# Loading the bounds' rows beside the queries, putting off VectorE's last parts, pacing GpSimd's splits, and moving staging, weight loads and low parts between queues and engines

## The chip, the cores and the metric

One core of one Trainium2 chip. The time is device microseconds (us) of one execution of the whole program. A kernel's time is the median over its runs.

## The reference

A transformer layer in float32 on x of 2 x 1024 tokens with 512 features: causal attention with rotary embedding (32 query heads, 8 key/value heads of 16), then layer normalization of x plus attention, then a mixture of experts (16 experts of 128 inner features, the best 2 per token, and a shared expert of 512), then layer normalization again.

```python
q, k, v = x @ Wq, x @ Wk, x @ Wv              # q and k turned by rotary embedding
probs = softmax(where(causal, q @ k.T / 4, -inf))
x = layernorm(x + (probs @ v) @ Wo)
shared = silu(g_s) * u_s @ shared_w_down.T    # g_s, u_s = split(x @ shared_w_gate_up.T)
w, e = top_k(softmax(x @ gate_w.T), 2)        # w divided by its sum
moe = sum over the two: w * (silu(x @ Wg[e]) * (x @ Wu[e])) @ Wd[e]
x = layernorm(x + moe + shared)
```

## The kernel before

Everything is written out by hand: each engine runs its own list, and semaphores tie the lists together. SP and ACT issue most DMAs, GpSimd the indirect ones. Float32 products that need accuracy are made of three reduced-precision products, so most operands have a high part (a copy in the narrow type) and a low part (operand minus high part).

**Projections** (`project_qkv`). Four chunks of 512 tokens, three sets each: set 0 holds keys and values, sets 1 and 2 the queries. PE multiplies, ACT squares, DVE multiplies by cos and sin (L279) and adds to `rot` (L291, L292), ACT makes the high and DVE the low part (L299), SP stores both (`store_set`, L131). From the squares come norms, which bound each row's scores; ACT copies and splits them (L199, L206), DVE finishes (L309), SP stores them to `m_s` (`store_norms`, L140). At chunk 2 SP loads queries and keys of groups 0 and 1 (`load_first`), at chunk 3 the bounds' rows of both (`load_norms`, L697), which are rows of the same `q_st`. DVE's smallest norms give `bound` and the flag `loose`; GpSimd writes `bound` into `k_st` (L397) for both parities. Every engine but ACT then loads `loose` and branches (`where_loose`); the body is not entered here.

**Attention** (`attend`). 16 groups (batch, key/value head) of 4 query heads; parity is g % 2. A group has 10 beats of two Exp units; PE scores a beat (L866) into a ring of three, ACT takes Exp (L758), DVE masks the diagonal tiles with `cap` in beats 0 to 2 and 7 to 9 (L846), PE weighs two beats later (L883). Scores of unit n wait for Exp n - 2. DVE copies sums out (L809); SP stages them as `o_c` (L736) and the denominators as `d_x` (L740), DVE inverts a pair of groups, SP spreads the inverses through memory (`spread_inverse`, L707, L709), and DVE divides (L825 to L831) beside later groups. GpSimd stages v (L764), builds `cap` (L774, L776), and splits `w_o` in four pieces as soon as it is loaded (L790, L792).

**After attention** (`transform`). PE projects 16 tiles (L1532); DVE adds x (L1357) and takes moments (L1312, L1317), ACT the square root (L1224) and the norm (L1168), PE transposes two tiles later (L1543), ACT and DVE split (L1179, L1335). The last pair's division is on GpSimd (`divide_last`, L1093 to L1097); projections of batch 1 wait for it (tile 8 for its first half, tile 12 for the second). DVE inverts the last pair behind tile 0's moments (L1363). ACT's queue loads the shared expert's weights, ACT splits them at tiles 1 to 8 (L1192), GpSimd makes the low parts (L1082, L1084). Then come logits, shared-expert units 0 to 7 (token chunk u // 4, slice u % 4), routing on DVE beside them, 47 expert tiles of 128 slots, and **the tail**: shared-expert units 8 to 15 on the late half, beside which GpSimd fetches the two result rows of each token (L1116) and makes the low parts (L1104), DVE adds them into `rows` (`weigh_in`, L1483), and the last normalization ends the program.

## Time and profile before

| | us |
|---|---|
| median of 3 runs | 745.38 (745.22 to 745.48) |
| the profiled execution | 747.8 |
| its span, first to last instruction | 746.0 |
| PE busy | 701.8 (94%) |
| ACT busy | 433.7 (58%) |
| DVE busy | 426.4 (57%) |
| GpSimd (POOL) busy | 177.5 (24%) |

The mean granted TensorE clock is 0.981 of 2.4 GHz. A timeline's row gives start and length of a group of instructions in us from the span's start; in brackets stands the idle time of the engine ahead of it, and what ended it. SPq and ACTq are the queues on which DMAs are issued: the length is that of the issuing, not of the transfer. A chain's row gives start, us, engine, tile and line. A row of groups gives count, busy us, mean ns, then idle us ahead and its releaser. A window's row gives its ends and length, busy us of PE, PEld, DVE, ACT and POOL, PE's granted clock, the DMA engines' busy share and GB/s. A row of DMA issues gives KB each and median us from issue to landing.

### The profile page before, as it was taken

The page shows a single profiled execution, that of the slowest core. Times are in us where ns is not written, and L with a number is a line of the kernel's source. Part 1 is how long each engine was busy: PE and PEld are TensorE (multiplying, and loading weights), DVE is VectorE, ACT ScalarE, POOL GpSimd, SP SyncE. Part 2 cuts the span into 40 slices and gives each one's busy share as a digit, 9 for nine tenths or more (in the row PEclk, how much of TensorE's full clock was granted, in tenths as well). Part 3 has the DMA queues.
Part 4 walks back from the last instruction along what each step waited for, and adds up shares of the span by engine and source line. Part 5 has one row for each costly group of instructions (what it writes and reads, how often), then busy time and mean ns, then how long its engine had stood idle before and what let it go on. Part 6 is the DMA issues. An engine that isn't in the chain of part 4 may idle for free.

```text
span 746.0 us, 12194 instructions
## 1 busy us (share of the span) xinstructions
PE 701.8 (94%) x4349; PEld 439.3 (59%) x4349; DVE 426.4 (57%) x762; ACT 433.7 (58%) x592; POOL 177.5 (24%) x174
## 2 busy tenths in 40 slices
PE   4999859999999999999979999998999999999993
PEld 3777613333333333333358888886777777778882
DVE  2999866454646564564647544572333333444986
ACT  3554449999999999999927443111222222321245
POOL 0534044000000000000008312144322333206881
PEclk9999959999999999999999999999999999999998
DMA  8145977465658675665383216009955555424574
GB/s 311 63 136 176 193 223 182 86 98 98 109 102 125 101 123 94 114 109 86 101 278 129 91 56 212 1 10 364 360 164 165 161 165 167 141 86 125 167 244 155
DMA packets 58284, 109.46 MB, mean 147 GB/s; under 512 B 11568, under 2 KB 23472, under 8 KB 58224
## 3 DMA queue, kind: packets, MB, share of 16 engines
q1 hardware_dynamic: 40864, 70.90, 39.1%
q0 software_dynamic: 6320, 20.71, 9.7%
q10 hardware_dynamic: 11040, 17.04, 6.4%
q8 instruction: 37, 0.61, 0.4%
q14 instruction: 23, 0.19, 0.1%
HBM read 72.19 MB, written 31.98 MB: 140 GB/s over the span
## 4 chain that ended last, share of the span: by engine, by line
PE 70%; issue 8%; ACT 8%; DVE 6%; SPq 4%; DMA 4%; POOL 0%; ACTq 0%; DVEq 0%
PE out_ps L883 13%; PE bank L1701 11%; PE ring L866 11%; PE bank L1572 11%; ACT prob L758 6%; PE bank L1711 5%; PE bank L1532 5%; PE bank L1617 5%; PE bank L1682 3%; PE acc L446 2%; DVE prod L279 2%; SPq L131 1%; DMA x_g<-x_scratch,table 1%; PE bank L1543 1%; DVE prob L846 1%
## 5 line engine op out<-in xcount | busy, mean ns | idle before, releaser
L758 ACT ACTIVATE prob<-ring 128x1024 f32<-128x1024 f32 (+1 forms) x320 | 266.5, 1022 | 3.6 <-PE ring L866 3.6
L883 PE MATMUL out_ps<-prob,v_st 128*32 128x512 f32 (+3 forms) x1536 | 158.6, 500 | 2.3 <-DVE prob L846 1.3
L866 PEld LDWEIGHTS ring<-q_st,k_st 64*128 64x128 f32 x768 | 66.6, 187 | 137.1 <-ACT prob L758 91.3
L866 PE MATMUL ring<-q_st,k_st 64*128 64x512 f32 (+3 forms) x768 | 131.3, 412 | 9.2 <-DMA q_st<-m_scratch 6.5
L846 DVE TENSOR_TENSOR prob<-prob,cap 128x256 f32<-128x256 f32 (+1 forms) x192 | 100.0, 539 | 68.3 <-ACT prob L758 66.7
L1701 PE MATMUL bank<-w_all,x_t 128*128 x376 | 91.7, 387 | 0.1
L1701 PEld LDWEIGHTS bank<-w_all,x_t 128*128 128x128 f32 x376 | 67.7, 190 | 9.3 <-issue 0.3
L1263 ACT ACTIVATE gate<-bank 128x128 f32<-128x128 f32 x47 | 13.0, 277 | 102.0 <-PE bank L1701 102.0
L1110 POOL DMA_INDIRECT x_g<-x_scratch,table x47 | 44.6, 950 | 97.5 <-PE bank L1682 95.8
L883 PEld LDWEIGHTS out_ps<-prob,v_st 128*32 128x32 f32 x1536 | 33.6, 108 | 42.5 <-issue 27.6
L1461 DVE TENSOR_TENSOR acts<-bank,gate 128x128 f32<-128x128 f32 x47 | 13.7, 292 | 77.8 <-ACT gate L1263 77.8
L764 POOL COPY v_st<-values 128x128 f32<-128x128 f32 x16 | 5.0, 311 | 212.5 <-PE out_ps L883 212.3
L446 PE MATMUL acc<-x_hi,w_hi 128*128 128x512 f32 x96 | 40.3, 419 | 10.8 <-DVE x_lo L266 10.8
L1711 PE MATMUL bank<-w_all,acts_t 128*128 x94 | 48.1, 593 | 0.5 <-DVE acts_t L1466 0.5
L1452 DVE COPY y<-bank 128x512 f32<-128x512 f32 x47 | 32.5, 692 | 13.1 <-PE bank L1711 13.1
L446 PE MATMUL acc<-x_hi,w_lo 128*128 128x512 f32 x96 | 38.3, 398 | 0.0
L446 PE MATMUL acc<-x_lo,w_hi 128*128 128x512 f32 x96 | 38.2, 398 | 0.0
L1116 POOL DMA_INDIRECT y_g<-y_scratch,slots x32 | 34.2, 1069 | 8.7 <-issue 8.6
L1682 PEld LDWEIGHTS bank<-ident,x_g 128*128 128x128 f32 x188 | 23.1, 141 | 22.0 <-issue 19.5
L1168 ACT ACTIVATE rows<-rows,offset,scale 128x512 f32<-128x512 f32 x32 | 25.1, 810 | 18.8 <-DVE offset L1325 16.9
L215 ACT ACTIVATE sq<-acc 128x1024 bf16<-128x1024 f32 (+1 forms) x12 | 12.2, 1020 | 36.7 <-PE acc L446 36.7
L1251 ACT ACTIVATE x_t<-bank 128x512 f32<-128x512 f32 x47 | 28.2, 599 | 9.2 <-issue 7.3
(224 smaller groups left out, 1128.5 us busy)
## 6 DMA issues: line engine op xcount, KB each, us to landing
y_scratch<-y ACTq DMA_DIRECT2D x47, 256.0 KB, 2.5
q_scratch<-parts SPq DMA_DIRECT2D x32, 256.0 KB, 3.5
q_st<-q_scratch SPq DMA_DIRECT2D x32, 256.0 KB
w_all<-in_w_gate_up SPq DMA_DIRECT2D x16, 512.0 KB, 8.9
k_st<-k_scratch SPq DMA_DIRECT2D x96, 64.0 KB
q_st<-q_scratch SPq DMA_DIRECT2D x32, 128.0 KB
rows<-in_x SPq DMA_DIRECT2D x4, 1024.0 KB, 9.7
o_c<-o_t SPq DMA_DIRECT2D x64, 64.0 KB, 3.8
```

Of the source, the lines that this page charges most:

```text
L446: last = nc.tensor.matmul(acc[s][:, half, :], a[:, k, j * P:(j + 1) * P], b[:, k, chunk_cols(n)], start=i == 0, stop=i == len(terms) - 1)
L758: nc.scalar.activation(prob_view(kt, j, a, b), score_view(ring[n % 3], kt, half, j), ACT.Exp, scale=SCALE).then_inc(expd, 1)
L846: nc.vector.tensor_tensor(diag, diag, cap[:].unsqueeze(1).to_broadcast([P, heads, P]), ALU.min).then_inc(masked, 1)
L866: last = nc.tensor.matmul(view[:, 2 * z + jj if j is None else z, :], k_st[parity][rows, kt * P:(kt + 1) * P], q_st[parity][rows, jj, a:b] ...
L883: last = nc.tensor.matmul(out_ps[VW * h:VW * (h + 1), a:b], v_st[g % 2][:, kt, :], prob_of(kt)[:, h, a - first_of(kt):b - first_of(kt)], s ...
L1110: nc.gpsimd.indirect_dma_start(x_g[tile % DEPTH][:], None, x_s[:], bass.IndirectOffsetOnAxis(ap=table[:, tile:tile + 1], axis=0)).then_inc ...
L1532: last = nc.tensor.matmul(wo_ps[t % 2][:], x[:, k, at:at + P], w[:, k, :], start=j == 0, stop=j == len(terms) - 1)
L1572: last = nc.tensor.matmul(pair_of_banks(u)[up][:], w[:, k, first_col:first_col + INTER], x[:, k, :], start=j == 0, stop=j == len(terms) - 1)
L1617: last = nc.tensor.matmul(sums_ps[t][:], x[:, t * P:(t + 1) * P], w[:], start=p == 0 and j == 0, stop=p == SHARED - 1 and j == 2)
L1682: last = nc.tensor.transpose(x_ps[tile % 2][:, k * P:(k + 1) * P], x_g[tile % DEPTH][:, k * P:(k + 1) * P], ident[:])
L1701: last = nc.tensor.matmul(gu_ps[b][:, 0:2 * INTER], x_t[b][:, k, :], w.rearrange("p e n -> p (e n)"), start=k == 0, stop=k == KC - 1)
L1711: nc.tensor.matmul(y_ps[b][:], acts_t[b][:], w_all[:, bass.ds(e, 1), GU:].rearrange("p e n -> p (e n)"), start=True, stop=True).then_inc(e ...
```

## The change

What it does, by place:

- Projections: SP stores a chunk's norms ahead of the next chunk's set 0; it loads the bounds' rows of parity 0 ahead of parity 1's queries, and those of parity 1 behind them. DVE takes the last norms' minimum ahead of the bounds. The last low parts, the last high part and the last norms' split go to DVE, behind the masks of beat 2 of group 0 (`last_parts`); ACT no longer splits the last norms. GpSimd builds `cap` first of all, stages v for groups 0 and 1 ahead of the bounds, and writes parity 1's bounds behind the branch.
- Attention: GpSimd splits one piece of `w_o` in each of groups 1 to 4, behind the weighing of key tile 1, and stages v there.
- Its end: ACT's queue stages the last denominators; ACT loads the square root's table ahead of that. SP spreads the last inverses ahead of loading x. GpSimd's queue loads the shared weights, behind the arrival of the inverses; ACT splits them at tiles 5 to 12. DVE inverts behind tile 0's scale and offset.
- Tail: the low parts of units 8 to 15 go from GpSimd to DVE; GpSimd fetches without a break; rows are added in other portions; tiles 7 to 11 are scaled at unit 14, and tiles 7 to 9 normed at unit 15.

**SP's queue at chunk 2**, before (m_scratch holds the norms, parts the split sets; q_st and k_st are what PE scores with):

```order
L131 DMA q_scratch<-parts 16x8x512 x4
L687 DMA q_st<-q_scratch 32x2x1024
L690 DMA k_st<-k_scratch 16x1024 x2
L691 DMA k_st<-k_scratch 16x1024
L692 DMA q_st<-q_scratch 16x2x1024
L131 DMA q_scratch<-parts 16x8x512 x4
L131 DMA k_scratch<-parts 8x8x512 x4
L697 DMA q_st<-m_scratch 2x2x1024 x4
```

and with the change:

```order
L131 DMA q_scratch<-parts 16x8x512 x4
L718 DMA q_st<-m_scratch 2x2x1024 x2
L708 DMA q_st<-q_scratch 32x2x1024
L711 DMA k_st<-k_scratch 16x1024 x2
L712 DMA k_st<-k_scratch 16x1024
L713 DMA q_st<-q_scratch 16x2x1024
```

The four loads from m_scratch have moved up past eight stores, two of them past a parity's queries too.

**GpSimd behind its last staging of v** (s_gu and s_dn are shared weights), with the change:

```order
L1114 DMA s_gu<-in_w_gate_up 128x4x256
L1115 DMA s_dn<-in_w_down 128x512
L1114 DMA s_gu<-in_w_gate_up 128x4x256
L1115 DMA s_dn<-in_w_down 128x512
L1131 TENSOR_TENSOR a_hi<-o_c,d_c 128x512
L1133 TENSOR_TENSOR o_c<-o_c,d_c 128x512
L1135 TENSOR_TENSOR a_lo<-o_c,a_hi 128x512
L1114 DMA s_gu<-in_w_gate_up 128x4x256
L1115 DMA s_dn<-in_w_down 128x512
```

Before, no load stood on GpSimd, and the division stood behind two slices' low parts.

**VectorE in the tail, units 14 and 15**, before:

```order
L1344 TENSOR_TENSOR late_act<-bank,late_gate 128x512
L1483 SCALAR_TENSOR_TENSOR rows<-y_g,weights,rows 128x512 x4
L1322 RECIPROCAL scale<-spread 128x5
L1328 SCALAR_TENSOR_TENSOR offset<-moments,scale 128x5
L1510 TENSOR_TENSOR rows<-rows,bank 128x512
```

and with the change:

```order
L1525 SCALAR_TENSOR_TENSOR rows<-y_g,weights,rows 128x512 x4
L1364 RECIPROCAL scale<-spread 128x5
L1370 SCALAR_TENSOR_TENSOR offset<-moments,scale 128x5
L1386 TENSOR_TENSOR late_act<-bank,late_gate 128x512
L1539 TENSOR_TENSOR late_act_lo<-late_act,late_act_hi 128x512
L1525 SCALAR_TENSOR_TENSOR rows<-y_g,weights,rows 128x512 x2
L1564 TENSOR_TENSOR rows<-rows,bank 128x512
```

The last low part is now VectorE's own, and the scale of five tiles stands ahead of the last product.

The diff, cut to its core:

```diff
@@ project_qkv: sync
         for n in range(CHUNKS):
+            if n >= 1:
+                store_norms(n - 1)
             store_set(n, 0)
-            if n >= 1:
-                if n == 3:
-                    sp.wait_ge(norm_stored, 2 * NORM_STORES * DMA)
-                    for parity in range(2):
-                        for z in range(2):
-                            load_norms(sp, z, parity, 0, parity)
-                store_norms(n - 1)
             if n == 2:
                 load_first(0)
             store_set(n, 1)
             if n == 2:
+                sp.wait_ge(norm_stored, 2 * NORM_STORES * DMA)
+                for z in range(2):
+                    load_norms(sp, z, 0, 0, 0)
                 load_first(1)
+                for z in range(2):
+                    load_norms(sp, z, 1, 0, 1)
             store_set(n, 2)
@@ project_qkv: scalar
-        norm_to_high(CHUNKS - 1)
@@ project_qkv: vector
         multiply_half(LAST, 0)
+        dve.wait_ge(normed, CHUNKS)
+        nc.vector.tensor_reduce(least[0:96, CHUNKS - 1:CHUNKS], norm[0:96, :], AX.X, ALU.min).then_inc(top_least, 1)
+        dve.wait_ge(top_least, 5)
+        nc.vector.tensor_reduce(least_row[0:96, :], least[0:96, :], AX.X, ALU.min).then_inc(top_least, 1)
         dve.wait_ge(top_turned, 2)
...
         turn(LAST)
-        make_low(LAST - 1)
+    def last_parts(dve, parts_done=(high, LAST + 1), norm_done=(norm_high, CHUNKS)):
+        before, last = (LAST - 1) % 2, LAST % 2
+        dve.wait_ge(high, LAST)
+        nc.vector.tensor_tensor(parts[:, SETS - 1, :, 1, :], rot[before][:], parts[:, SETS - 1, :, 0, :], ALU.subtract).then_inc(low, 1)
         dve.wait_ge(turned, LAST + 1)
         dve.wait_ge(stored[SETS], (CHUNKS - 1) * SET_STORES * DMA)
-        nc.vector.tensor_copy(parts[:, SETS, :, 0, :], rot[LAST % 2][:]).then_inc(high, 1)
-        make_low(LAST)
-        split_norms(CHUNKS - 1)
+        nc.vector.tensor_copy(parts[:, SETS, :, 0, :], rot[last][:]).then_inc(parts_done[0], 1)
+        dve.wait_ge(norm_stored, (CHUNKS - 1) * NORM_STORES * DMA)
+        nc.vector.tensor_copy(norm_hi[0:96], norm[0:96]).then_inc(norm_done[0], 1)
+        dve.wait_ge(*parts_done)
+        nc.vector.tensor_tensor(parts[:, SETS, :, 1, :], rot[last][:], parts[:, SETS, :, 0, :], ALU.subtract).then_inc(low, 1)
+        dve.wait_ge(*norm_done)
+        nc.vector.tensor_tensor(norm_lo[0:96], norm[0:96], norm_hi[0:96], ALU.subtract).then_inc(norm_low, 1)
@@ project_qkv: gpsimd
+        pool.wait_ge(projected, 3 * COLS)
+        pool.wait_ge(v_kept, 2)
+        stage_first(pool)
+        write_bound(pool, 0)
@@ attend: sync
-            for h in range(REP):
-                sp.dma_start(d_x[...], o_t[...]).then_inc(staged[g % 4], DMA)
+            if g < GROUPS - 1:
+                stage_sums(sp, g)
@@ attend: gpsimd
+        write_bound(pool, 1)
...
-        for k in range(KC):
-            nc.gpsimd.tensor_copy(wo_hi[:, k, :], wo_raw[:, k, :]).then_inc(wo_made, 1)
-            pool.wait_ge(wo_made, 2 * k + 1)
-            nc.gpsimd.tensor_tensor(wo_lo[:, k, :], wo_raw[:, k, :], wo_hi[:, k, :], ALU.subtract).then_inc(wo_made, 1)
-            pool.wait_ge(wo_made, 2 * k + 2)
         for g in range(2, GROUPS):
-            pool.wait_ge(weighed, (g - 1) * len(SEGS))
+            pool.wait_ge(weighed, (g - 1) * len(SEGS) + segs_until(1))
+            k = g - 2
+            if k < KC:
+                nc.gpsimd.tensor_copy(wo_hi[:, k, :], wo_raw[:, k, :]).then_inc(wo_made, 1)
+                pool.wait_ge(wo_made, 2 * k + 1)
+                nc.gpsimd.tensor_tensor(wo_lo[:, k, :], wo_raw[:, k, :], wo_hi[:, k, :], ALU.subtract).then_inc(wo_made, 1)
+                pool.wait_ge(wo_made, 2 * k + 2)
             pool.wait_ge(v_staged, g)
             stage_v(g)
@@ attend: vector
+                if g == 0 and beat == 2:
+                    last_parts(dve)
+                    nc.vector.tensor_tensor(fold[:], ident[:, 0:EXPERTS], ident[:, EXPERTS:2 * EXPERTS], ALU.add)
+                    nc.vector.memset(eps[:], 1e-5)
@@ transform: sync
             sp.wait_ge(*ended["weighed"])
+            spread_inverse(sp, LAST_PAIR)
             load_x(sp, 2)
             load_x(sp, 3)
-            spread_inverse(sp, LAST_PAIR)
@@ transform: gpsimd
+            pool.wait_ge(*ended["weighed"])
+            pool.wait_ge(inverse_in, (LAST_PAIR + 1) * DMA)
+            load_shared(0)
+            load_shared(1)
+            divide_last(0)
+            load_shared(2)
+            pool.wait_ge(*ended["divided"])
+            load_shared(3)
             shared_low(0)
+            divide_last(1)
             shared_low(1)
-            divide_last(0)
-            divide_last(1)
...
-            for u in range(HALF_CHUNKS * SHARED, CHUNKS * SHARED):
-                act_low(u)
...
+            for n in range(2 * T):
+                fetch(n)
@@ transform: scalar
-            act.wait_ge(*ended["weighed"])
-            act.wait_ge(*ended["divided"])
-            for p in range(SHARED):
-                load_shared(p)
+            nc.scalar.activation(spread[:, T - 1:T], eps[:, 0:1], ACT.Sqrt)
+            act.wait_ge(*ended["copied"])
+            stage_sums(act, GROUPS - 1)
...
-                if 1 <= t <= 2 * SHARED:
-                    shared_high((t - 1) // 2, (t - 1) % 2)
+                if 5 <= t < 5 + 2 * SHARED:
+                    shared_high((t - 5) // 2, (t - 5) % 2)
...
                 silu(u)
+                if u == late + 7:
+                    for t in range(FIRST_ROWS, 10):
+                        norm(t, T + 2)
                 act_to_high(u)
...
-            root_some(FIRST_ROWS, 12, T + 12)
-            for t in range(FIRST_ROWS, 12):
+                    root_some(FIRST_ROWS, 12, T + 12)
+            for t in range(10, 12):
                 norm(t, T + 2)
@@ transform: vector
                 average(t, t + 1)
+                if t >= 2:
+                    turned_to_low(t - 2)
+                scale_and_offset(t, t + 1, t + 1)
                 if t == 0:
...
-                if t >= 2:
-                    turned_to_low(t - 2)
-                scale_and_offset(t, t + 1, t + 1)
...
-            WEIGHED_BESIDE = [(), (0, 1), (2, 3), (4, 5, 6), (7,), (8, 9, 10), (11, 12, 13), (14, 15)]
+            WEIGHED_BESIDE = [(), (0, 1), (2, 3, 4), (5, 6), (7, 8), (9, 10, 11), (12, 13, 14), (15,)]
...
+                late_act_low(u)
+                for t in mine[0 if u in (late + 4, late + 7) else 1:]:
                     weigh_in(t)
```

## Rows read from the trace of the kernel before

**Rows 1.** The page, part 4: shares of the chain that ended last, by engine.
```profile
PE 70%; issue 8%; ACT 8%; DVE 6%; SPq 4%; DMA 4%; POOL 0%; ACTq 0%; DVEq 0%
```

**Rows 2.** Timeline of SP's queue: start us, us, engine, line, operation, tiles, count.
```profile
92.83 1.48 SPq L697 DMA_DIRECT2D q_st<-m_scratch  x4
```

**Rows 3.** Timeline of PE; brackets: idle before the group, and its releaser.
```profile
101.02 1.54 PE L866 MATMUL ring<-q_st,k_st 64*128 64x512 f32 x6 [6.46 <-DMA q_st<-m_scratch]
```

**Rows 4.** Timeline of ACT at attention's start.
```profile
102.30 0.63 ACT L206 ACTIVATE norm_hi<-norm 96x512 fp32r<-96x512 f32 x1 [8.65 <-DMA m_scratch<-norm_lo]
102.84 4.70 ACT L758 ACTIVATE prob<-ring 128x1024 f32<-128x1024 f32 x6
```

**Rows 5.** Timeline of DVE at attention's start.
```profile
94.94 1.20 DVE L279 TENSOR_TENSOR prod<-acc,sin_s 128x1024 f32<-128x1024 f32 x1
100.44 1.23 DVE L299 TENSOR_TENSOR parts<-rot,parts 128x1024 fp32r<-128x1024 f32 x1
105.36 0.18 DVE L833 TENSOR_TENSOR fold<-ident 128x16 f32<-128x16 f32 x1 [1.70 <-issue]
```

**Rows 6.** ACT's Exps: the page's group (part 5), then the timeline.
```profile
L758 ACT ACTIVATE prob<-ring 128x1024 f32<-128x1024 f32 (+1 forms) x320 | 266.5, 1022 | 3.6 <-PE ring L866 3.6
125.55 1.51 ACT L758 ACTIVATE prob<-ring 128x1024 f32<-128x1024 f32 x2 [0.70 <-PE ring L866]
128.07 24.98 ACT L758 ACTIVATE prob<-ring 128x1024 f32<-128x1024 f32 x29 [1.02 <-PE ring L866]
```

**Rows 7.** Masks L846 in all, in 117 to 127.2 alone, and GpSimd's timeline.
```profile
L846 DVE TENSOR_TENSOR prob<-prob,cap x192: 413/426/1760, 105.5 to 373.1; 128x256 f32<-128x256 f32 x128, 128x512 f32<-128x512 f32 x64
L846 DVE TENSOR_TENSOR prob<-prob,cap 128x256 f32<-128x256 f32 (+1 forms) x10 | 9.2, 990 | 4.8 <-ACT prob L758 4.8
117.41 1.28 POOL L792 TENSOR_TENSOR wo_lo<-wo_raw,wo_hi 128x512 fp32r<-128x512 f32 x1
```

**Rows 8.** Attention's end: timelines of DVE and PE, then the chain.
```profile
378.78 0.18 DVE L1317 BATCH_NORM_AGGREGATE moments<-stats 128x2 f32<-128x6 f32 x1
385.36 0.55 DVE L1363 RECIPROCAL d_x<-d_x 128x64 f32<-128x64 f32 x1 [6.40 <-DMA d_x<-o_t]
387.09 0.94 PE L1543 MATMUL bank<-ident,rows 128*128 128x128 f32 x4 [4.43 <-ACT rows L1168]
388.03 4.08 PE bank L1532 x12
392.54 2.76 PE bank L1532 x12
```

**Rows 9.** Windows at attention's end; DMA issues of the whole run.
```profile
384.00:386.00 2.00, 0.00 (x0) 0.00 (x0) 0.60 (x3) 0.00 (x0) 0.00 (x0) 1.00 1.07 369
s_dn<-in_w_down ACTq DMA_DIRECT2D x4, 256.0 KB, 8.6
```

**Rows 10.** Timeline of GpSimd at attention's start.
```profile
93.37 4.66 POOL L397 CAST k_st<-bound 3x1024 fp32r<-3x1024 f32 x4 [28.05 <-DVE bound L340]
```

**Rows 11.** Staging and spreading of pair 0: timelines of SP and DVE.
```profile
147.94 2.49 SPq L740 DMA_DIRECT2D d_x<-o_t  x4
151.62 0.55 DVE L815 RECIPROCAL d_x<-d_x 128x64 f32<-128x64 f32 x1 [3.76 <-DMA d_x<-o_t]
153.69 0.67 SPq L709 DMA_DIRECT2D d_c<-r_scratch  x1
163.89 0.69 DVE L825 TENSOR_TENSOR a_hi<-o_c,d_c 128x512 fp32r<-128x512 f32 x1 [1.60 <-DMA d_c<-r_scratch]
```

**Rows 12.** Tail: timelines of GpSimd, DVE, PE, DVE.
```profile
676.90 0.97 POOL L1116 DMA_INDIRECT y_g<-y_scratch,slots  x1
691.36 2.83 DVE L1483 SCALAR_TENSOR_TENSOR rows<-y_g,weights,rows 128x512 f32<-128x512 f32 x2
731.70 0.50 PE L1617 MATMUL bank<-s_dn_hi,late_act_hi 128*128 128x512 f32 x1 [0.65 <-POOL late_act_lo L1104]
737.17 0.16 DVE L1322 RECIPROCAL scale<-spread 128x1 f32<-128x1 f32 x1 [0.83 <-ACT spread L1272]
```

More of the change, by code:

```diff
@@ L709, in spread_inverse, with stage_sums @@
         eng.dma_start(d_c[pair % 2][:], r_s[pair].unsqueeze(1).to_broadcast([2 * REP, HEAD, SEQ])).then_inc(inverse_in, DMA)
+    def stage_sums(eng, g):
+        pair, at = g // 2, 64 * (g % 2)
+        for h in range(REP):
+            eng.dma_start(d_x[pair % 2][at + HEAD * h:at + HEAD * (h + 1), :], o_t[g % 2][VW * h + HEAD:VW * h + HEAD + 1, :]
+                          ).then_inc(staged[g % 4], DMA)
     def sync(sp, all_stored):
@@ L737, in sync @@
                              ).then_inc(staged[g % 4], DMA)
-            for h in range(REP):
-                sp.dma_start(d_x[pair % 2][at + HEAD * h:at + HEAD * (h + 1), :], o_t[parity][VW * h + HEAD:VW * h + HEAD + 1, :]
-                             ).then_inc(staged[g % 4], DMA)
+            if g < GROUPS - 1:
+                stage_sums(sp, g)
             if g % 2 and pair < LAST_PAIR:
@@ L1489, in _, with late_act_low @@
             dve.wait_ge(summed, HALF_CHUNKS * TILES)
-            WEIGHED_BESIDE = [(), (0, 1), (2, 3), (4, 5, 6), (7,), (8, 9, 10), (11, 12, 13), (14, 15)]
+            WEIGHED_BESIDE = [(), (0, 1), (2, 3, 4), (5, 6), (7, 8), (9, 10, 11), (12, 13, 14), (15,)]
+            def late_act_low(u):
+                _, act, high, low = acts_of(u)
+                dve.wait_ge(act_high, u + 1)
+                tt(low[u % 2][:], act[:], high[u % 2][:], ALU.subtract).then_inc(act_split, 1)
             for u in range(late, CHUNKS * SHARED):
+                mine = WEIGHED_BESIDE[u - late]
                 product(u)
@@ L1496, in _ @@
                     dve.wait_ge(summed, 3 * TILES)
-                if u == late + 5:
+                elif u == late + 5:
                     scale_and_offset(0, FIRST_ROWS, T + 1)
-                mine = WEIGHED_BESIDE[u - late]
-                for t in mine:
+                    weigh_in(mine[0])
+                elif mine and u < late + 7:
+                    weigh_in(mine[0])
+                late_act_low(u)
+                for t in mine[0 if u in (late + 4, late + 7) else 1:]:
                     weigh_in(t)
```

93 lines of the change are left out of this document (45 added, 48 removed).

## Prediction

> **What bounds it now.** I read the chain that ended last first: PE holds 70% of it, and "issue", DMA and SPq make up most of what no engine works through [rows 1]. So a change pays only where PE, or ACT in attention, stands still on that chain. Next I took the timelines by engine at the four places that the diff touches; each shows who waits and for what.
>
> *Attention's start.* PE starts the first score at 101.02, after 6.46 idle put down to the load of the bounds' rows, m_scratch to q_st [rows 3]. SP issued that load only at 92.83, behind the stores of three sets [rows 2]. ACT waits 8.65 for a store to land before it splits the last norms, and its first Exp starts at 102.84, 1.8 after the first score [rows 4]. VectorE writes the last parts (one of 1.23 is shown) and norms before it comes to its branch and first mask at 105.4 [rows 5].
>
> *Attention.* ACT's 320 Exps hold 266.5 us with 3.6 idle in all [rows 6]. Its last two idle stretches are 0.70 and 1.02, ahead of 125.55 and 128.07 [rows 6]; the other 1.88 lie before, while the pipeline fills. Ahead of the two, VectorE's masks take 990 ns on the mean instead of the median 426, since GpSimd splits w_o in those microseconds [rows 7]. After that attention is a chain of Exps and nothing else.
>
> *Attention's end.* VectorE stands 6.40 until the last sums d_x land, holding ACT's norm and PE's first transpose behind it: PE idles 4.43 and comes back at 1.2 GHz, so that its next twelve matmuls take 4.08 instead of 2.76 and four transposes 0.94 [rows 8]. While the sums were on their way, 369 GB/s of the shared experts' weights and of x moved [rows 9].
>
> *Tail.* GpSimd's late low part slows VectorE's additions of y_g: a pair takes 2.83 beside it, about half of that alone [rows 12]. The last down projection waits 0.65 for GpSimd; five norms then hold ACT's next square root back, and VectorE idles 0.83 for it [rows 12].
>
> **The change part by part.**
>
> *A, first Exp.* The rows' load now stands right behind the queries of its parity, some 9 us earlier on SP. Its issue to landing before was at most 101.02 - 92.83 = 8.2, so it lands by 82.5 + 8.2 = 90.7. What is late next: PE must see the last product written, the branch on the loose flag, and two bounds' rows from GpSimd. The last product keeps its length; the norms' minimum only changes place with the bounds [rows 5], so it ends near 95.9. A branch costs VectorE 1.70 [rows 5]; PE's, hidden so far, costs between nothing and that, and I take 1.4, nearer the one row there is: 97.3. GpSimd's bounds start 0.8 later, but two casts of 1.17 stand before the branch instead of four [rows 10]: 96.7, so they don't decide. The first score is at 97.3. ACT no longer waits for the norms' store, so its first Exp follows after 0.9: 98.2 against 102.84, **4.6 gained**. VectorE's turn ends near 98, its branch at 99.7, its first mask when it is wanted. Bounds: 0.9 if the score stays at 101.02, 5.3 if PE's branch costs nothing. The last parts (two low parts of 1.23 [rows 5], two casts, the norms' low part, fold and eps) are now some 4.5 us behind the masks of beat 2; the masks of beat 7 had 4.8 idle ahead of them [rows 7], so only the copy after beat 5 may slip by some tenths, at no cost. Their stores stay ahead of group 2's queries on SP, which had half a group to spare; cost nothing. The filling gaps of 1.88 stay, since PE comes from idling again.
>
> *B, splits.* One cast and one subtract (1.28 [rows 7]; 2 us together) now follow the weighing of (1,1) in groups 1 to 4, and end as beat 7's masks begin. The gaps 0.70 and 1.02 go: **1.7 gained**, bounds 0 and 2.0.
> What the splits do to the masks is the lock that the Trainium skill tells of (SBUF — State Buffer, section "SBUF: two separate sides": a VectorE instruction with two SBUF inputs and a GpSimd one that reads SBUF exclude each other for a whole instruction); by it a mask of 0.43 behind a subtract of 1.28 would last 1.7, and the longest was 1.76, so the trace agrees. By it too, paced splits would cost VectorE just as much in sum, but under its idle time.
>
> *C, end of attention.* Of the eight staging DMAs on SP four go to ACT's queue and run beside the others (2.5 us less), the weights' eight loads leave ACT for GpSimd's queue and start after the inverses are in, and SP spreads the inverses before it loads x. In a quiet stretch the same sums were in 1.2 after their last issue (147.94 + 2.49 to 151.62) [rows 11]: 377.5 + 1.2 = 378.7, at worst the old 385.4 less 2.5 = 382.9. The square root's table load (1.28) goes under the last masks. Moment 0 is out at 378.96 [rows 8], so the first norm ends at 380.6, before the third projection ends (387.09 - 4.43 = 382.66). Gone are 4.43 idle, 4.08 - 2.76 = 1.32, and half of the transposes' 0.94: 6.2. Thereafter PE needs 2.76 + 0.44 = 3.2 per tile and VectorE 2.9, so PE keeps going. From this I take 0.2 for small waits on the new queue: **6.0 gained**. Two deadlines guard it. The ninth projection, at 382.7 + 0.4 + 5 x 3.2 = 399.1, needs GpSimd's first division. d_c is issued near 381.8; it lands 10.2 later beside group loads [rows 11], 3 later at the rate of rows 9; I take 6, since 2 MB of x follow it: 387.8. Four load issues then cost 1.25 each, as indirect DMAs do [rows 12], and three operations of 1.3 to 1.4 [rows 7] 4.1: 396.9, with 2.2 to spare. An issue may cost 0.95 to 3.8 (a weight tile has four pieces per partition where an indirect one has one). The other is ACT's first split of a weight, now at tile 5, near 395.8; the smaller loads took 8.6 to land from ACT's queue [rows 9], so 387.8 + 2.5 + 8.6 = 398.9 is up to 3 late, about what PE's transposes have in hand behind their norms.
> Against this move speaks the same page of the Trainium skill ("The DVE blocks DMA trap"): descriptors of a GpSimd DMA cannot be written while VectorE holds the shared ports. By it the issues would wait for VectorE; no row here shows a direct load on that queue. At these tiles VectorE reads PSUM and one SBUF operand, and the sum would then be what I have.
>
> *D, tail.* Eight subtracts of 1.3 leave GpSimd for VectorE at about 0.62, where a collision cost it 1.3 (2.83 less 1.53); a block of three rows is then 0.6 + 0.62 + 3 x 2.14 + 0.3 = 7.9 of PE's 8.16, so PE keeps its pace if y_g is there: 1.25 per fetch, two a row, from 675 [rows 12], row 12 in at about 712, wanted at 721. ACT loads two more tables (1.28 each) while it has slack; its last high part ends 0.6 later (730.35), behind three norms. VectorE's low part ends at 731.0, row 15 at 732.5, tile 12's moments at 734.1 instead of 734.83, and ACT is free, so its scale starts at 735.55 instead of 737.17 [rows 12]: **1.6 gained**, the pace of 1.84 per tile behind it unchanged. Bounds -1 and 2.
>
> Moved only: cap and v_st go to GpSimd's idle time in the projections (28.05 [rows 10]); routing and expert tiles are relative to PE and shift whole.
>
> **Sum:** 4.6 + 1.7 + 6.0 + 1.6 = 13.9. The profiled execution took 747.8 (span 746.0): 733.9. The median of the runs shown is 745.38, 2.4 lower: **731.5**.
>
> **Rivals.** *R1, start stays bound:* something else in the queue lands last and the first score stays near 101. For: DMA was saturated until 98. Against: the queries were issued before 80. It leaves 0.9 of A: 735.2. *R2, GpSimd's queue late:* with d_c at its upper bound (392.0) and 2 us per issue, the division ends at 392.0 + 8 + 4.1 = 404.1, 5.0 late: 736.5; mild forms from 733. The Trainium skill's trap above would be one road to it. *R3, VectorE binds the tail:* a fetch 3 us late stops it and the low part behind it: 1 to 3 lost, 732.5 to 734.5. *R4, slower than before:* the same place as R2, one mechanism: four issues ahead of the division cost 4X, loss 4X - 7.2; it eats 13.9 from X = 5.3 us, 1.4 times the upper bound; at X = 6, 748.3 by the median. *R5, nothing changes:* the stalls only swap their causes (the bounds' write at the start, new traffic beside the staging): about 745.
>
> **Numbers.** Main case 0.64 (729.5 to 733.5), R1 0.10, R2 0.14, R3 0.06, R4 0.03, R5 0.03. Range 729.0 to 737.0 leaves out R4, R5, the far part of R2 and combinations, under 2 in 10. A measurement of this kernel tells 0.2%, 1.5 us, from no change: faster 0.94, same 0.03, slower 0.03.
>
> **What would show it.** First Exp near 98; no mask over 0.7 us in group 0; no ACT gap after group 0 starts but two; PE without a gap from 374 less the shift, at full clock; weight issues on GpSimd near 1.25 each and the division done before the ninth projection; last down projection begun 0.6 earlier behind the last product. Wrong if the first score waits on a DMA again, or PE waits on GpSimd at the ninth tile.

## The result and the profile after

The changed kernel takes **737.03 us** (736.9 to 737.08, 4 runs) against 745.43 (745.22 to 746.02, 4 runs): ratio 0.9886, 95% interval 0.9869 to 0.9903, so 8.4 us less where 13.9 were forecast. It lies outside the main case (729.5 to 733.5) and on the upper edge of the stated range (729.0 to 737.0). Its profiled execution took 737.08 us with a span of 735.1; that of the kernel before took 747.8 with 746.0.

The two traces are compared by a ledger. It cuts each span at events that both kernels have: the first Exp's start, the last Exp's end, the start of the last w_o matmul, the start of the first expert's gate matmul, the start of the last late product, and the end of the last norm. Each column is one execution, in us; "again" is a second profiled execution of the same kernel, and the last two are experiments told below.

| stretch | before | before, again | after | after, again | late_splits | combined |
|---|---|---|---|---|---|---|
| up to the first Exp | 102.84 | 100.87 | 98.52 | 98.28 | 98.19 | 98.04 |
| to the last Exp's end | 270.09 | 269.39 | 267.62 | 267.58 | 267.65 | 268.25 |
| to the last w_o matmul | 62.51 | 64.23 | 60.24 | 61.46 | 56.39 | 56.41 |
| to the first expert | 78.56 | 77.51 | 78.16 | 78.40 | 77.60 | 78.04 |
| to the last product | 214.37 | 214.28 | 214.34 | 214.30 | 214.33 | 214.26 |
| to the last norm's end | 15.21 | 15.21 | 13.72 | 13.72 | 13.74 | 12.99 |
| sum | 743.58 | 741.49 | 732.60 | 733.74 | 727.90 | 727.99 |

**Start.** The page's chain, and then the timelines of PE and ScalarE, after:

```profile
PE 74%; ACT 8%; DMA 6%; issue 5%; DVE 5%; SPq 1%; POOL 1%; ACTq 0%; POOLq 0%; DVEq 0%
```
```profile
80.41 0.76 SPq L718 DMA_DIRECT2D q_st<-m_scratch  x2
97.69 1.54 PE L899 MATMUL ring<-q_st,k_st 64*128 64x512 f32 x6 [3.54 <-issue]
98.52 4.75 ACT L784 ACTIVATE prob<-ring 128x1024 f32<-128x1024 f32 x6 [4.66 <-PE ring L899]
104.51 46.40 ACT L784 ACTIVATE prob<-ring 128x1024 f32<-128x1024 f32 x55 [1.24 <-PE ring L899]
```

The rows' load leaves SP at 80.4 instead of 92.8 [rows 2], the first score no longer waits for a DMA [rows 3], and the first Exp follows it by 0.83 instead of 1.82 [rows 4]. After it ScalarE stands once for long, 1.24: 55 Exps follow without a gap, and no later idle stretch reaches 0.3. No mask is long any more; their line of source, after:

```profile
L875 DVE TENSOR_TENSOR prob<-prob,cap x192: 424/426/745, 99.6 to 366.3; 128x256 f32<-128x256 f32 x128, 128x512 f32<-128x512 f32 x64
```

The longest, the very first, lasts 745 ns, where the longest was 1760 [rows 7]; behind it none is above 693.

**End of attention.** SP's and GpSimd's timeline, after, with what each engine issued or computed:

```profile
373.47 0.34 SPq L728 DMA_DIRECT2D r_scratch<-d_x  x1
375.71 0.65 SPq L730 DMA_DIRECT2D d_c<-r_scratch  x1
376.40 1.01 SPq L722 DMA_DIRECT2D rows<-in_x  x2
384.85 0.97 POOL L1114 DMA_DIRECT2D s_gu<-in_w_gate_up  x1 [40.80 <-DMA d_c<-r_scratch]
385.81 0.59 POOL L1115 DMA_DIRECT2D s_dn<-in_w_down  x1
387.67 1.33 POOL L1131 TENSOR_TENSOR a_hi<-o_c,d_c 128x512 fp32r<-128x512 f32 x1
390.46 1.29 POOL L1135 TENSOR_TENSOR a_lo<-o_c,a_hi 128x512 fp32r<-128x512 f32 x1
```

And who waited, on ScalarE, VectorE and PE:

```profile
393.48 1.06 ACT L1235 ACTIVATE s_gu_hi<-s_gu 128x1024 fp32r<-128x1024 f32 x1 [4.60 <-DMA s_dn<-in_w_down]
395.06 0.69 DVE L1377 TENSOR_TENSOR t_lo<-bank,t_hi 128x512 fp32r<-128x512 f32 x1 [4.73 <-ACT t_hi L1222]
397.06 0.63 PE L1597 MATMUL bank<-ident,rows 128*128 128x128 f32 x4 [2.01 <-ACT rows L1211]
```

The stall for the sums [rows 8] is gone: PE runs from the last weighing to 395. But it is replaced by another. GpSimd has the inverses 8.5 us after the end of their issue (375.71 + 0.65 to 384.85) and issues the first weights only then; they land at 393.46, 7.1 after the issue of s_dn ended; and ScalarE, whose split of them is due at 388.9, holds the norm behind it and so PE for 2.01. The windows show what the wait brings with it; columns are busy us of PE, PEld, DVE, ACT, POOL, then the granted clock, DMA share and GB/s:

```profile
386.00:390.00 4.00, 4.00 (x21) 3.31 (x20) 3.20 (x8) 1.65 (x3) 3.92 (x5) 1.00 1.06 407
390.00:394.00 4.00, 4.00 (x22) 3.27 (x21) 0.29 (x2) 0.52 (x1) 3.92 (x6) 1.00 1.02 375
394.00:397.00 3.00, 1.05 (x5) 0.55 (x3) 1.87 (x5) 2.10 (x5) 2.65 (x2) 1.00 1.00 367
397.00:401.00 4.00, 3.94 (x13) 3.22 (x14) 3.03 (x8) 3.10 (x6) 3.40 (x3) 0.61 0.49 178
```

PE, busy in full until 394, is busy for 1.05 of the next 3 us, and comes back at a granted clock of 0.61 on the mean of 4 us. DMA is full (share 1.0 and above) at 367 to 407 GB/s until 397, so the weights travel in a full stretch.

**Tail.** VectorE's timeline, after:

```profile
718.88 0.69 DVE L1386 TENSOR_TENSOR late_act<-bank,late_gate 128x512 f32<-128x512 f32 x1 [1.61 <-PE bank L1626]
720.99 0.69 DVE L1539 TENSOR_TENSOR late_act_lo<-late_act,late_act_hi 128x512 fp32r<-128x512 f32 x1 [1.43 <-ACT late_act_hi L1246]
726.24 0.13 DVE L1364 RECIPROCAL scale<-spread 128x1 f32<-128x1 f32 x1
```

The scale of tile 12 follows the last product by 7.36; before it was 737.17 - 728.37 = 8.8 [rows 12]. The idle time of 0.83 ahead of it is gone.

### The profile page after: what moved, and what is told of

Same layout as the page of the kernel before. It is cut to its first block, busy times and chain, and to the rows that moved or that the text cites. A ratio compares the mean times of both kernels' runs of the same rounds, so it can differ in the third digit from the quotient of the medians.

```text
span 735.1 us, 12199 instructions
## 1 busy us (share of the span) xinstructions
PE 701.0 (95%) x4349; PEld 439.6 (60%) x4349; DVE 419.5 (57%) x771; ACT 435.3 (59%) x594; POOL 169.8 (23%) x174
## 4 chain that ended last, share of the span: by engine, by line
PE 74%; ACT 8%; DMA 6%; issue 5%; DVE 5%; SPq 1%; POOL 1%; ACTq 0%; POOLq 0%; DVEq 0%
PE out_ps L916 13%; PE bank L1755 11%; PE ring L899 11%; PE acc L466 10%; PE bank L1626 9%; ACT prob L784 6%; PE bank L1765 6%; PE bank L1671 4%; PE bank L1586 3%; PE bank L1736 3%; DMA q_st<-m_scratch 1%; PE bank L1609 1%; DVE rows L1525 1%; DMA d_c<-r_scratch 1%; DMA s_dn<-in_w_down 1%
## 5 line engine op out<-in xcount | busy, mean ns | idle before, releaser
L875 DVE TENSOR_TENSOR prob<-prob,cap 128x256 f32<-128x256 f32 (+1 forms) x192 | 96.3, 515 | 71.9 <-ACT prob L784 70.2
L1211 ACT ACTIVATE rows<-rows,offset,scale 128x512 f32<-128x512 f32 x32 | 25.2, 810 | 14.0 <-DVE offset L1367 14.0
```

The source lines that it names most:

```text
L875: nc.vector.tensor_tensor(diag, diag, cap[:].unsqueeze(1).to_broadcast([P, heads, P]), ALU.min).then_inc(masked, 1)
```

## The experiments

Each kernel is the changed one with one edit unless said otherwise. They ran on several chips, each beside the kernel before (medians 746.17 to 746.83, single runs 743.91 to 750.24), so they are read by their ratios to it and, above all, by the stretches of the ledger. A distance to after_again is the difference of the two ratios times 746.2; with intervals of 0.2 to 0.3% on each side, only one above some 2.5 us stands by itself.

**after_again, before_again: how far two executions differ.** No edit.

> The kernel before once more. Its profiled execution took 747.8 us beside a median of 745.4, the changed kernel's 737.08 beside 737.03. If the profiler adds some 2.4 to this kernel, the profiled time is near 747.8 again; if it was one execution with a slower stretch, it is near 745.4, and the comparison of the two traces shows where those 2.4 were.

> The changed kernel once more, as the baseline of the others. Nine profiles of it and of its variants show the first score at 97.2 to 98.4 where the rows are loaded early, and the kernel before shows 101.0 and 99.0 in its two profiles. If what varies in the kernel before is that load, the changed kernel's median is 737 to 738 here and its spread is narrower than the 5 us of the kernel before. If the varying stretch is another, its spread is as wide.

Measured: before 746.34 (744.93 to 749.41, 10 runs), profiled 745.67. After 738.01 (737.05 to 738.86, 5 runs), ratio 0.9886 (0.9865 to 0.9907), the same ratio as at first. The profiler adds nothing of note, and the ledger says where the two executions of the kernel before part: 1.97 before the first Exp. PE's first score in before, again:

```profile
98.99 1.54 PE L866 MATMUL ring<-q_st,k_st 64*128 64x512 f32 x6 [4.32 <-DMA q_st<-m_scratch]
```

SP issued the load a little later than in the first profile (93.43 against 92.83 [rows 2]), yet it was in 2.0 sooner. So the wait of [rows 3] was 6.46 in one execution and 4.32 in the other. The spread of the changed kernel is narrower here (1.8 us against 3.1 of the kernel before beside it), but several of its variants spread over 4 to 5, so this load isn't the only part that varies. A second one lies at the first expert, where PE waits for the gathered x in every execution. In eleven of the fourteen that wait is 1.00 to 1.85 and the stretch takes 77.5 to 78.6; in the three where it is longest (1.97 in loads_on_sp, 2.17 in parts_first, 2.21 in tail_before) the granted clock falls behind it and the stretch takes 80.1 to 80.4. Of parts_first:

```profile
504.00:508.00 4.00, 3.58 (x11) 3.00 (x12) 0.78 (x2) 0.00 (x0) 2.12 (x3) 0.59 1.08 371
```

A third one is the stall at attention's end, whose form also changes from execution to execution. After, again, has two waits of PE there and its slow clock behind the second:

```profile
396.39 0.63 PE L1597 MATMUL bank<-ident,rows 128*128 128x128 f32 x4 [1.64 <-ACT rows L1211]
403.52 1.20 PE L1616 MATMUL bank<-fold,logit_t 128*128 128x16 f32 x8 [1.48 <-ACT logit_t L1229]
```
```profile
397.00:401.00 4.00, 4.00 (x20) 3.25 (x19) 2.84 (x7) 2.86 (x6) 3.84 (x4) 1.00 0.50 184
405.00:409.00 4.00, 4.00 (x14) 3.06 (x14) 0.00 (x0) 1.76 (x2) 2.81 (x2) 0.66 0.00 0
```

The first profile lacks the second wait only because PE, slowed, came to the folding at 404.19, just as ScalarE's logit_t was done (403.56 + 0.57).

**late_splits: is it the weights?** ScalarE's splits move from tiles 5 to 12 to tiles 7 to 14; GpSimd's second division moves ahead of its first low parts.

```diff
-                if 5 <= t < 5 + 2 * SHARED:
-                    shared_high((t - 5) // 2, (t - 5) % 2)
+                if 7 <= t < 7 + 2 * SHARED:
+                    shared_high((t - 7) // 2, (t - 7) % 2)
...
-            shared_low(0)
             divide_last(1)
+            shared_low(0)
```

> Theory W (the shared experts' first weights are late): in the changed kernel ScalarE stands 4.60 us at its sixth tile until the first weights land at 393.5, the norms and transposes behind it stop PE for 2.0, and PE's clock then falls to one half for about 3 us, some 1.5 more. Splits two tiles (6.4 us) later find the weights there: about 3.5 less, 733.5 us, no gap of ScalarE or PE between tiles 5 and 9. Rival N (something else is next: the division for the thirteenth projection, or the low parts of the weights): PE stops elsewhere in the same loop, 736 to 738.

Measured 733.34 (732.16 to 733.68), ratio 0.9827 (0.9803 to 0.9852), 4.4 below after_again. ScalarE's first split and the same windows:

```profile
394.89 1.05 ACT L1235 ACTIVATE s_gu_hi<-s_gu 128x1024 fp32r<-128x1024 f32 x1
```
```profile
394.00:397.00 3.00, 3.00 (x17) 2.48 (x16) 2.20 (x5) 2.54 (x4) 2.84 (x3) 1.00 1.01 369
397.00:401.00 4.00, 4.00 (x26) 3.47 (x25) 1.57 (x5) 2.42 (x4) 4.00 (x3) 1.00 0.95 358
```

Nobody waits for the weights, PE keeps 1.00, and the stretch to the last w_o matmul falls to 56.39, 3.85 and 5.07 below the two profiles of after, 6.12 and 7.84 below those of before. The edit's second part moved nothing that PE waited for: in after PE waits for GpSimd nowhere in this stretch, and the second division, done at 402.8, is wanted at 411.5. Theory W holds, and rival N doesn't. The stall is also larger than its first profile showed. Nine executions have the splits at tiles 5 to 12 and the sums in time. In eight of them PE waits 0.90 to 2.01 at a transpose, in eight 1.48 to 1.51 at the folding of the logits, and in five the clock falls behind one of the two; their stretch takes 58.32 to 61.83. In late_splits and combined both waits are gone, and it takes 56.4.

**loads_first: why not load them earlier?**

```diff
             pool.wait_ge(*ended["weighed"])
-            pool.wait_ge(inverse_in, (LAST_PAIR + 1) * DMA)
             load_shared(0)
             load_shared(1)
+            pool.wait_ge(inverse_in, (LAST_PAIR + 1) * DMA)
```

> GpSimd issues the first two experts' weights as soon as the last weighing is done, ahead of its wait for the inverses. Theory W: they land by 384, ScalarE doesn't wait, 733.5 us. Rival T (traffic): 1 MB and more beside the inverses' way through memory makes the inverses land later than 384.2; up to 3.8 us are free before the ninth projection, as the division has the queue to itself; if they land 8 later, PE waits 4 at the ninth projection and the time is 737.5 or more.

Measured 738.24 (737.23 to 739.34), ratio 0.9892 (0.9869 to 0.9915): no gain. The traffic did harm, but at a place that neither theory named, one step earlier:

```profile
378.95 0.55 DVE L1408 RECIPROCAL d_x<-d_x 128x64 f32<-128x64 f32 x1 [5.38 <-DMA d_x<-o_t]
380.10 0.50 PE L1586 MATMUL bank<-wo_hi,a_hi 128*128 128x512 f32 x1 [3.17 <-DVE rows L1399]
```

This is the stall of the kernel before come back [rows 8]: the sums' small DMAs, issued 0.6 later than in after, are all in 6.2 later beside the weights (378.86 against 372.66). The median landing of one was 6.7, against 2.4 in after.

**quiet_inverse: what holds the inverses for 8.5 us?**

```diff
             spread_inverse(sp, LAST_PAIR)
+            sp.wait_ge(inverse_in, (LAST_PAIR + 1) * DMA)
             load_x(sp, 2)
```

> SP loads x only when the inverses are in. Theory Q (it is x that holds the inverses back for 8.5 us): they land about 3 us after their issue at 375.7, the weights are issued 5 us earlier and land before ScalarE wants them: 733.5 us. Rival L (the spreading transfer takes 8.5 us by itself, as 8 rows are read 16 times each in many small pieces): they land at 384 as before, the weights too, 737 us, and if x is then late for the ninth tile at 401, more.

Measured 738.07 (736.49 to 740.72), ratio 0.9893 (0.9867 to 0.9919). SP's timeline and the windows of the inverses' way:

```profile
375.65 0.65 SPq L730 DMA_DIRECT2D d_c<-r_scratch  x1
382.43 0.94 SPq L722 DMA_DIRECT2D rows<-in_x  x2
```
```profile
376.00:378.00 2.00, 2.00 (x12) 1.65 (x11) 1.93 (x5) 1.26 (x3) 0.00 (x0) 1.00 0.23 68
378.00:380.00 2.00, 2.00 (x12) 1.67 (x11) 1.25 (x5) 1.30 (x2) 0.00 (x0) 1.00 0.50 135
380.00:382.00 2.00, 2.00 (x10) 1.64 (x9) 1.54 (x5) 0.76 (x3) 0.00 (x0) 1.00 0.23 59
```

Alone on its way, the transfer still takes 6.1 from the end of its issue to SP's next instruction and 6.8 to GpSimd's (383.08); in after it was 8.5 to GpSimd's. While its bytes move, the DMA share stays near a half:

```profile
378.00:380.50 2.50, 2.50 (x15) 2.07 (x14) 1.75 (x5) 1.41 (x2) 0.00 (x0) 1.00 0.50 134
```

What holds it at that rate isn't shown. x costs it 1.7, so mostly theory L is right. GpSimd starts 1.8 earlier, but x's 2 MB now share the same microseconds with the weights, whose first s_dn takes 9.3 from issue to landing (7.7 in after), and ScalarE waits 4.52 until 393.38, as before. Here order alone gave nothing, since the same bytes had to pass in the same stretch.

**loads_on_sp: is it GpSimd's queue?** SP waits for the inverses and issues the first two experts' loads in GpSimd's place.

```diff
             load_x(sp, 3)
+            sp.wait_ge(inverse_in, (LAST_PAIR + 1) * DMA)
+            for p in range(2):
+                sp.dma_start(gu_raw[p][:], ...).then_inc(sw_in[p], DMA)
+                sp.dma_start(dn_raw[p][:], ...).then_inc(sw_in[p], DMA)
...
-            load_shared(0)
-            load_shared(1)
             divide_last(0)
```

> SP issues the first two experts' weights, on the same event as GpSimd did. Theory D (bytes in flight set the landing): they land 7 us after the issue as from GpSimd, at 392 to 393, and ScalarE still waits 3.5 to 4.6: 736 to 737 us. Rival G (GpSimd's way of issuing makes them late): from SP they land in 3 to 4 us, at 389, ScalarE doesn't wait, 733.5 us. In both the division is done 3 us earlier, which nobody waits for.

Measured 735.74 (734.42 to 739.25), ratio 0.9863 (0.9836 to 0.9891). The DMA view of the first two experts' loads (issued from 384 to 388; KB each, median us from issue to landing), first of this kernel, then of after:

```profile
s_gu<-in_w_gate_up SPq DMA_DIRECT2D x2, 512.0 KB, 6.2
s_dn<-in_w_down SPq DMA_DIRECT2D x2, 256.0 KB, 7.3
```
```profile
s_gu<-in_w_gate_up POOLq DMA_DIRECT2D x2, 512.0 KB, 7.5
s_dn<-in_w_down POOLq DMA_DIRECT2D x2, 256.0 KB, 8.1
```

The first weights were in 1.9 earlier (ScalarE's split at 391.56, after 2.65 of waiting): 1.05 because their second load was issued at 384.76 instead of 385.81, and 0.87 by a shorter way. Rival G's 3 to 4 us from SP are not there, so mostly theory D holds; but load for load the way from SP is 0.6 to 1.6 shorter, and what makes GpSimd's longer isn't shown. PE no longer waits at the transpose, only 1.50 at the folding, and the stretch takes 58.32. The 1.9 won there are lost again to the slow clock behind the gathered x. The gain, 1.7 by the ratios, is inside what the intervals leave open.

**rows_late: the start alone.** The bounds' rows load again behind the stores of three sets, and a chunk's norms are stored behind the next chunk's set 0 again.

```diff
+            store_set(n, 0)
             if n >= 1:
+                if n == 3:
+                    sp.wait_ge(norm_stored, 2 * NORM_STORES * DMA)
+                    for parity in range(2):
+                        for z in range(2):
+                            load_norms(sp, z, parity, 0, parity)
                 store_norms(n - 1)
-            store_set(n, 0)
...
-                sp.wait_ge(norm_stored, 2 * NORM_STORES * DMA)
-                for z in range(2):
-                    load_norms(sp, z, 0, 0, 0)
                 load_first(1)
-                for z in range(2):
-                    load_norms(sp, z, 1, 0, 1)
```

> The changed kernel with the bounds' rows loaded where they were, behind the stores of three sets. If their load set the first score, PE starts it near 101 instead of 97.7, the first Exp ends 3.3 later and the time is 740.3 us. Rival (PE's branch and GpSimd's bounds are about as late as the load was, or ScalarE is): 737 to 738.

Measured 740.95 (739.2 to 742.0), ratio 0.992 (0.9896 to 0.9943), 2.5 above after_again. The first score:

```profile
100.12 1.54 PE L899 MATMUL ring<-q_st,k_st 64*128 64x512 f32 x6 [5.84 <-DMA q_st<-m_scratch]
```

With the load in its old place three executions began the first score at 98.99, 100.12 and 101.02; with it in the new place eleven began between 97.17 and 98.44. The wait is real, and SP's order sets it. What was wrong is to price it from one execution.

**parts_first: VectorE's last parts.** They run ahead of the branch again (the waits in the branch's body, which isn't entered, are fitted to that).

```diff
         turn(LAST)
+        last_parts(dve)
...
                 if g == 0 and beat == 2:
-                    last_parts(dve)
```

> The changed kernel with VectorE's last parts ahead of its branch, as they were. By the prediction they lie behind the first score's condition and only delay the first masks by some 4 us, of which part is free: GpSimd and PE wait for nothing of them. First Exp unchanged at 98.5; the first mask comes near 103.5, 4 later than now, and the ring of Exps, three deep, fills before: 1 to 3 us lost, 738 to 740. Rival (PE's weighing has that slack): 737.

Measured 739.32 (738.58 to 741.51), ratio 0.9898 (0.9877 to 0.992), 0.9 above after_again. Its trace, the first masks and the Exps:

```profile
104.72 2.63 DVE L875 TENSOR_TENSOR prob<-prob,cap 128x256 f32<-128x256 f32 x6 [0.87 <-issue]
```
```profile
98.79 4.75 ACT L784 ACTIVATE prob<-ring 128x1024 f32<-128x1024 f32 x6 [4.44 <-PE ring L898]
108.28 42.53 ACT L784 ACTIVATE prob<-ring 128x1024 f32<-128x1024 f32 x50 [4.74 <-PE ring L898]
```

The first mask is 5.1 later than in after (99.64) and the gap in the filling grows from 1.24 to 4.74, so attention from first to last Exp takes 270.98 instead of 267.6: 3.4 lost there. In this execution 1.0 came back up to the last w_o matmul, where PE stood 0.90 and 1.48 but kept its clock, and 2.1 more were lost up to the first expert to the slow clock behind the gathered x. It is the slowest of the six runs, 2.2 above their median, about what those 2.1 are. The loss in attention is above the 1 to 3 expected; but the median is only 0.9 above, inside the intervals. By the trace, without putting these parts off, the early rows would have brought little of what they brought; by the medians that isn't shown.

**splits_together: GpSimd's splits.** The four pairs stand in one piece again.

```diff
         pool.wait_ge(wo_in, DMA)
+        for k in range(KC):
+            nc.gpsimd.tensor_copy(wo_hi[:, k, :], wo_raw[:, k, :]).then_inc(wo_made, 1)
...
-            k = g - 2
-            if k < KC:
```

> The changed kernel with GpSimd's four pairs of splits in one piece again. By the prediction the masks beside them last 1.0 to 1.8 and ScalarE stands twice, 1.7 in all: 738.7 us. Rival (the gaps came from the start's lateness, with VectorE behind its last parts and norms; with the first mask 6 us earlier it has the slack): 737.

Measured 737.39 (737.03 to 741.68), ratio 0.9885 (0.9858 to 0.9913): the end doesn't tell it from the changed kernel. In the trace the splits start at 120.98, 22.5 behind the first Exp (13.9 in before), since w_o is loaded only at 120.86. One mask beside the first of them lasts 1099 ns. ScalarE's timeline:

```profile
104.47 28.71 ACT L784 ACTIVATE prob<-ring 128x1024 f32<-128x1024 f32 x34 [1.26 <-PE ring L898]
134.34 16.24 ACT L784 ACTIVATE prob<-ring 128x1024 f32<-128x1024 f32 x19 [1.16 <-PE ring L898]
```

The two gaps of before do not come back: they stood 22.7 and 25.2 behind the first Exp, beside the slow masks, and here ScalarE runs through that time. The gap of 1.16 is another one, 35.9 behind it, at the start of group 2. Ahead of it PE waits for a load, and loads_first, whose splits are paced, has the same wait; PE's timelines of the two:

```profile
133.80 0.73 PE L898 MATMUL ring<-q_st,k_st 64*128 64x512 f32 x4 [1.24 <-DMA q_st<-m_scratch]
133.35 0.73 PE L899 MATMUL ring<-q_st,k_st 64*128 64x512 f32 x4 [0.66 <-DMA q_st<-m_scratch]
```

The stretch from first to last Exp takes 268.77, 1.2 more than in after, and without this wait it would take what after takes. So the rival holds as far as this run goes: with the first mask 6 us earlier the gaps are gone without pacing. What pacing would be worth where the splits fall on the masks as they did before, this run doesn't show, since its splits came later.

**tail_before and high_first: the tail.** tail_before has all of the tail as before. high_first moves ScalarE's norms 7 to 9 behind the last high part:

```diff
                 silu(u)
+                act_to_high(u)
                 if u == late + 7:
                     for t in range(FIRST_ROWS, 10):
                         norm(t, T + 2)
-                act_to_high(u)
```

> The changed kernel with the tail as before: GpSimd makes the late low parts, ScalarE's norms 7 to 11 follow the last high part. By the prediction the tail gave 1.6, by the two traces 1.5: 738.6 us. Rival (what the tail shows is shift and the medians' part): 737.

> The changed kernel with ScalarE's norms 7 to 9 behind the last high part instead of ahead of it. In the trace VectorE's last low part waits 1.43 for that high part. Theory H: row 15 and tile 12's moments come 1.2 earlier and the end with them, 735.9 us. Rival N5: five norms of 0.81 then stand ahead of tile 12's square root, as they did before the change, and give 0.5 to 1.2 of it back: 736.5 to 737.

Measured: tail_before 740.26 (737.98 to 742.6), ratio 0.9905 (0.9879 to 0.9932), its last stretch 15.20; high_first 737.41 (735.42 to 738.37), ratio 0.9875 (0.9855 to 0.9896), its last stretch 13.01. VectorE in high_first:

```profile
718.78 0.69 DVE L1386 TENSOR_TENSOR late_act<-bank,late_gate 128x512 f32<-128x512 f32 x1 [1.61 <-PE bank L1626]
720.17 0.69 DVE L1539 TENSOR_TENSOR late_act_lo<-late_act,late_act_hi 128x512 fp32r<-128x512 f32 x1 [0.70 <-ACT late_act_hi L1246]
```

The last stretch is the steadiest of all: 15.20 or 15.21 in three executions with the old tail, 13.72 to 13.74 in those with the new one, 13.01 and 12.99 with the high part ahead. The edits are worth 1.49 and 0.7 more, the latter by the trace alone, since the medians differ by less than the runs spread. It is less than theory H's 1.2: the low part now starts 1.39 after the product's start instead of 2.11, and the 0.70 that VectorE still waits are the high part itself, which theory H had counted as idle time to be won.

**combined: late_splits, quiet_inverse and high_first in one.**

> Splits of the weights two tiles later, x loaded when the inverses are in, and the last high part ahead of the norms. Theory W with H: 3.5 and 1.2 less, 732.3 us. If only the weights' lateness was real: 733.5. If the stall moves to another wait: 736 to 737.

Measured **732.26** (731.77 to 733.55), ratio 0.9811 (0.9792 to 0.9829): 5.6 below after_again, the fastest of all, and below both kernels. By the ledger its gain is the weights' (56.41) and the tail's (12.99); nothing of quiet_inverse is seen there, and 732.26 isn't told from late_splits' 733.34 by the intervals.

## Why the prediction was 5.5 us off

**The ledger of the error.** The six stretches stand for the parts A, B, C, nothing, nothing and D of the forecast, 4.6, 1.7, 6.0, 0, 0 and 1.6; the first pair of profiles gave 4.32, 2.47, 2.27, 0.40, 0.03 and 1.49, in sum 10.98 of 13.9. The second pair gave 2.59, 1.81, 2.77, -0.89, -0.02 and 1.49, in sum 7.75. The medians gave 8.4. So of the 5.5 missed, 3.7 are in C, the other stretches of the first pair are 0.8 better than forecast, and 2.6 are the distance between that pair and the medians.

**C, where the step failed.** The mechanism was seen: the prediction had ScalarE's first split due near 395.8 and the weights in at 398.9, "up to 3 late", and wrote it off as "about what PE's transposes have in hand". Shifted by the 6.3 gained ahead of it that is 389.5 and 392.6; measured were 388.9 and 393.45. The lateness was 4.60 and what PE had in hand covered 2.6 of it, so PE stood 2.01, and the clock of 0.61 after it cost 1.5 more: from start to start the eight logits matmuls behind it and the next twelve took 3.19 and 3.03, against 1.93 and 2.75 at full clock in late_splits. The sum of idle time and clock is 3.5; late_splits, with neither, is 3.85 shorter. Against the second profile of after, late_splits is 5.07 shorter: there ScalarE, behind since the first split, was late with logit_t too, and PE stood a second time, 1.48, a wait that the prediction did not name. The same edit without this stall gives 6.12 from the first pair of profiles, where 6.0 was forecast, and 7.84 against the second profile of before, where the slow clock behind the old stall lasted longer; so all of the term was real, and the one deadline priced at nothing ate more than half of it. Its inputs were off in both directions: the inverses took 8.5 where 6 was taken (inside the bounds of 3 to 10.2), the four issues 2.8 where 5.0 was taken, and the division was done at 391.7 for a projection at 392.06, 0.3 ahead. The step that failed is the price: weights late by the prediction's own sum were taken to cost nothing.

**A and the median.** The first Exp came at 98.52, forecast 98.2, the score at 97.69, forecast 97.3: 0.3 to 0.4 late in that profile. The rest of the error is put down, by one comparison, to the last line of the sum. It took the 2.4 by which the profiled execution was above the median as something that lies beside the change. But between the two profiles of the kernel before, 2.0 of 2.1 lay in the very stretch whose wait the change removes; executions differ in how long [rows 3] lasts. (Their other stretches differ too, by 0.7, -1.7 and 1.05, and nearly cancel.) The typical gain of A is nearer 3.4 (the three old scores' mean, 100.04, less 97.6, and 1.0 by which ScalarE follows sooner; an estimate from 14 executions) than 4.6.

**B and the gaps of filling.** The two gaps went, as forecast, but the cause given, GpSimd's pacing, isn't shown: they are gone in splits_together too. Putting the parts off is not needed for it either, as parts_first has the gaps of filling alone; which of the changes removed them stays open. So the size of B came out without its mechanism shown. Attention gained 0.8 more in the first pair of profiles (0.1 in the second), as the filling gaps fell from 1.88 to 1.24; "The filling gaps of 1.88 stay" was wrong. The prediction put no price of its own on putting the parts off; the trace of parts_first does: 3.4 in attention, once the rows are early.

**D** was 1.49 for 1.6, by its own steps: the high part behind three norms, the low part on VectorE, ScalarE free at the scale of tile 12.

**Rivals.** R2 would have given 736.5, near the result, but not by its mechanism: GpSimd's issues took 0.57 to 0.97, the cheap end, and the division was in time. The stall stood one queue further, at ScalarE. So the number agreed with R2 and the place with the main case's own caveat. The Trainium skill's trap (SBUF — State Buffer, "The DVE blocks DMA trap"), which the prediction named as a road to R2, has VectorE's hold on the ports delay the descriptors of a GpSimd DMA. Here the same four loads took 6.9 to 8.5 from GpSimd and 5.3 to 7.9 from SP; whether the 0.6 to 1.6 between them are the trap, no run shows. The same page's lock between VectorE and GpSimd ("SBUF: two separate sides") agrees with splits_together, where a mask of 683 ns lasts 1099 beside GpSimd's first splits, and the cast and the subtract take 944 and 1617 instead of 612 and 1283.

## What to carry to other kernels

A deadline that comes out late by one's own arithmetic is a term of the sum: subtract what the waiting engine has in hand, measured in the trace, follow what else stands behind it, and count that TensorE may come back at half its clock: behind these waits it did so in five of nine executions. Before a profiled execution is shifted to the median, ask which wait holds the difference; if it is the wait that the change removes, the gain shrinks with it, and a second profile of the old kernel tells. Before a gap in an experiment is taken for the old one come back, look where it stands and what it waits for. And where a stretch was full of bytes, changing their order moved the stall and changing their queue shortened it; giving the consumer two tiles more before it asks removed it.

## What the runs showed of the hardware

A transfer that spreads 32 KB to 512 KB by broadcast reads took 6.8 us until GpSimd went on, with nothing beside it; while its bytes moved the DMA share stayed at 0.50 and the rate at 134 GB/s, where a full stretch has 369 [rows 9]. Beside 2 MB of x it took 8.5. GpSimd's direct loads of 512 and 256 KB cost it 0.97 and 0.59 for the first pair and 0.79 and 0.57 for the next. Four small DMAs of 4 KB landed after 2.4 (median) in quiet and 6.7 beside 1.5 MB of weights. TensorE's granted clock fell to half behind waits of 1.5 to 2.2 us in some executions and not in others of the same or nearly the same kernel: behind a wait of 1.64 in after, again, it stayed at 1.00, behind one of 2.01 in after it fell. And two executions of one kernel differ by 2 us at a single DMA wait (6.46 and 4.32), though the load was issued within 0.6 of the same time.
